# Two layer normalisations moved into the matmuls that follow them, and a new order of work in the turn

## The edit

x1 and x2 are transposed as they are. The mean is taken out of the weights instead: each row of `W0` and of the product `GT` of Wq and Wk is centred over the features, once, at the start. 1/std of the second block multiplies the matmul's result on VectorE (`rs[1]`, with mean_abs(w0) now inside `W0T`), that of the third goes into the softmax as the exponential's scale, with the row maximum multiplied by it. Stage T1 comes first in the turn, ahead of TB. VectorE does the scan and x3 ahead of the statistics of x1. GpSimd takes the power for the second block behind the cuts and ahead of that for the first, in the next turn.

```diff
@@ -33,7 +33,7 @@
 
 
 
-STAGES = ("TB", "TC", "DX", "MB", "QK", "T1", "F0", "W0", "UA", "TX", "UB", "WG", "VG", "T2", "SC",
+STAGES = ("T1", "TB", "TC", "DX", "MB", "QK", "F0", "W0", "UA", "TX", "UB", "WG", "VG", "T2", "SC",
           "TA", "GA", "WU", "WT", "O", "WD")
 NEW = {"TC", "TX", "VG", "GA", "TA"}
 MID = {"TB", "DX", "MB", "QK", "UA", "UB"}
...
@@ -583,11 +587,15 @@
                                                vaug[q][:, b, h, :], start=True, stop=True)
                             shut(mm, *half(b))
                     if stage in ("T1", "T2"):
+                        src = x1 if stage == "T1" else x2
                         for b in range(GB):
                             o = open_(stage, b)
-                            pe.wait_ge(nrm_ready[stage == "T2"], GB * z + b + 1)
+                            if stage == "T1":
+                                pe.wait_ge(x1_ready, z + 1)
+                            else:
+                                moved("F0", b)
                             for c in range(EC):
-                                mm = pe.transpose(o[:, c * P:(c + 1) * P], nrm[:, b, c * P:(c + 1) * P], ident[:, :])
+                                mm = pe.transpose(o[:, c * P:(c + 1) * P], src[:, b, c * P:(c + 1) * P], ident[:, :])
                             shut(mm, stage, b)
                     if stage == "F0":
                         for b in range(GB):
...
@@ -735,12 +743,6 @@
                     act.wait_ge(full[k], value)
                     return ps[k], clear[k]
 
-                def normalise(i, src, group, done):
-                    act.wait_ge(shift_ready[i], group + 1)
-                    for b in range(GB):
-                        act.activation(nrm[:, b, :], src[:, b, :], ACT.Identity, scale=rs[i][:, b:b + 1],
-                                       bias=shift[i][:, b:b + 1]).then_inc(done, 1)
-
                 def turned_copies(stage, dst):
                     for b in range(GB):
                         o, done = filled(stage, b)
...
@@ -761,8 +763,11 @@
                         o, done = filled(stage, i)
                         dst = (flat(W0T) if stage == "W0" else WGU[:, i, 0, :] if stage == "WG" else
                                WGU[:, i, 1, :] if stage == "WU" else flat(WD)[:, i * INNER:(i + 1) * INNER])
-                        act.activation(dst, o.bitcast(F16)[:, 0:(2 * E if stage == "W0" else INNER)],
-                                       ACT.Copy).then_inc(done, 1)
+                        if stage == "W0":
+                            act.activation(dst, o.bitcast(F16)[:, 0:2 * E], ACT.Identity,
+                                           scale=mean_abs[:, 0:1]).then_inc(done, 1)
+                        else:
+                            act.activation(dst, o.bitcast(F16)[:, 0:INNER], ACT.Copy).then_inc(done, 1)
 
                 def products_out(stage):
                     for b in range(GB):
...
@@ -780,7 +785,7 @@
                 weights = isinstance(m, int) and m == 0
                 starting = isinstance(n, int) and n == 0
                 if z is not None:
-                    normalise(1, x1, z, nrm_ready[0])
+                    turned_copies("T1", x1T)
                 if m is not None:
                     key_copy("TB", keyT[q][:, 1, :])
                 if n is not None:
...
@@ -792,8 +797,6 @@
                                        ACT.Exp).then_inc(done, 1)
                     o, done = filled("MB")
                     act.activation(thr[q][:, :], o[:, 0:16], ACT.Exp).then_inc(done, 1)
-                if z is not None:
-                    turned_copies("T1", x1T)
                 if weights:
                     weight_copies("W0")
                 if n is not None:
...
@@ -817,8 +820,6 @@
                     normalise_rows(y)
                 if n is not None:
                     vg_copy(0)
-                if z is not None:
-                    normalise(2, x2, z, nrm_ready[1])
                 if n is not None:
                     for b in range(1, GB):
                         vg_copy(b)
...
@@ -836,16 +837,19 @@
                     act.activation(glog[:, :, :], gexp[:, :, :], ACT.Ln, bias=1.0).then_inc(g_log, 1)
                 if starting:
                     o, done = filled("GT")
-                    act.activation(GT[:, :, :], o[:, :].rearrange("p (c n) -> p c n", c=2), ACT.Copy,
-                                   scale=1.0 / 16.0).then_inc(done, 1)
+                    act.wait_ge(gt_centred, 2)
+                    for f in range(EC):
+                        a = act.activation(GT[:, f, :], o[:, f * E:(f + 1) * E], ACT.Identity, scale=1.0 / 16.0,
+                                           bias=gt_mean[:, f:f + 1])
+                    a.then_inc(done, 1)
                 if y is not None:
                     scale_rows(y, (0, 1))
                 if z is not None:
+                    act.wait_ge(maxed, z + 1)
                     for b in range(GB):
                         o, done = filled("SC", b)
-                        act.wait_ge(maxed, GB * z + b + 1)
-                        act.activation(ew[:, b, :], o[:, 0:P], ACT.Exp, bias=negmax[:, b:b + 1],
-                                       accum_out=esum[:, b:b + 1]).then_inc(done, 1)
+                        act.activation(ew[:, b, :], o[:, 0:P], ACT.Exp, scale=rs[2][:, b:b + 1],
+                                       bias=negmax[:, b:b + 1], accum_out=esum[:, b:b + 1]).then_inc(done, 1)
                 if n is not None:
                     o, done = filled("GA")
                     act.activation(ncs[:, :], o[:, P:2 * P], ACT.Copy)
...
@@ -969,6 +973,8 @@
                 if m is not None:
                     cut(bank, 0)
                     cut(bank, 1)
+                if z is not None:
+                    power(1, z)
                 if n is not None:
                     power(0, n)
                     shifts(0, n)
...
@@ -980,7 +986,6 @@
                     scale_heads(1)
                 if z is not None:
                     power(2, z)
-                    shifts(2, z)
                 if m is not None:
                     scale_heads(2)
                     scale_heads(3)
...
@@ -993,9 +998,6 @@
                         mean = vg[r][:, b, E + 2 * NH:VG].unsqueeze(2).broadcast_to([P, NH, DH])
                         pool.tensor_tensor(vaug[p][:, b, :, 0:DH], cg[:, p, b, :].rearrange("p (h d) -> p h d", h=NH),
                                            mean, ALU.subtract).then_inc(vaug_ready, 1)
-                if m is not None:
-                    power(1, m)
-                    shifts(1, m)
                 if m is None and z is not None:
                     power(3, z)
                     shifts(3, z)
...
@@ -1088,7 +1090,15 @@
 
                 link(dve.tensor_scalar(w_raw[n], w_raw[n], mean_inv[:, n:n + 1], ROUND, ALU.mult, ALU.add))
                 link(dve.tensor_scalar(w_raw[n], w_raw[n], ROUND, 1.0, ALU.subtract, ALU.min))
-                dve.tensor_scalar(w_tern[n], w_raw[n], -1.0, None, ALU.max).then_inc(tern, 1)
+                if n > 0:
+                    dve.tensor_scalar(w_tern[n], w_raw[n], -1.0, None, ALU.max).then_inc(tern, 1)
+                    return
+                link(dve.tensor_scalar(w_raw[0], w_raw[0], -1.0, None, ALU.max))
+                link(dve.tensor_reduce(w0_mean[:, :], w_raw[0], AX.X, ALU.add, negate=True))
+                link(dve.tensor_scalar(w0_mean[:, :], w0_mean[:, :], 1.0 / E, None, ALU.mult))
+                for c in range(EC):
+                    turned_in = dve.tensor_scalar(w_tern[0][:, c, :], w_raw[0][:, c, :], w0_mean[:, c:c + 1], None, ALU.add)
+                turned_in.then_inc(tern, 1)
 
             def row_max(y, batches):
                 some = slice(batches[0], batches[-1] + 1)
...
@@ -1169,9 +1179,10 @@
                 if y is not None:
                     statistics(3, x3, y)
                 if z is not None:
+                    dve.wait_ge(rstd[1], z + 1)
                     for b in range(GB):
                         o, done = filled("F0", b)
-                        dve.scalar_tensor_tensor(out=x2[:, b, :], in0=o[:, 0:E], scalar=mean_abs[:, 0:1],
+                        dve.scalar_tensor_tensor(out=x2[:, b, :], in0=o[:, 0:E], scalar=rs[1][:, b:b + 1],
                                                  in1=x1[:, b, :], op0=ALU.mult, op1=ALU.add).then_inc(done, 1)
                     moved("F0", GB - 1)
                     statistics(2, x2, z)
...
@@ -1224,12 +1235,22 @@
                     dve.tensor_tensor(nlf[:, :, 0:24].rearrange("p b (k h) -> p b k h", h=NH),
                                       gneg[:, :, :].unsqueeze(2).broadcast_to(rep),
                                       glog[:, :, :].unsqueeze(2).broadcast_to(rep), ALU.add).then_inc(g_ready, 1)
+                if isinstance(n, int) and n == 0:
+                    o, _ = filled("GT")
```

(24 more changed lines are left out.)

## The program it belongs to

```python
x = x + mlstm_cell(LN(x), ctx, ctx, ...)                  # 4 heads of 64, gated
x = x + LN(x) @ q(w0).T * mean_abs(w0)                    # second normalisation
x = x + softmax(LN(x) @ Wq @ (ctx @ Wk).T / 16) @ (ctx @ Wv)   # third
x = x + bitlinear(silu(bitlinear(LN(x), w_gate)) * bitlinear(LN(x), w_up), w_down)
# bitlinear: rows rounded to 8 bits, ternary weights, inner size 1024
```

## Where the time went without the edit

| what | value |
|---|---|
| median of 3 runs | 742.34 us (741.15 to 743.35) |
| the profiled execution | 741.37 us, span 739.6 us |
| TensorE matmul | 672.4 us busy (91%) |
| VectorE | 614.0 us (83%) |
| ScalarE | 573.3 us (78%) |
| GpSimd | 393.9 us (53%) |
| ScalarE normalisations `nrm`, L741, x128 | 66.3 us busy, 592 ns each |
| GpSimd powers `rs`, L943, x64 | 65.2 us busy, 1019 ns each |
| one steady turn, from one group's `nrm` of x2 (200.52) to the next (229.91) | 29.4 us |

### Its profile

One profiled execution on the slowest core, in us unless ns is written; L12 is line 12 of the kernel. 1 busy time (PEld: TensorE's weight loads), 2 busy tenths in 40 slices (PEclk: granted clock), 3 DMA queues, 4 the chain that ended last, 5 costly groups with the idle time before them and its releaser, 6 DMA issues.

```text
span 739.6 us, 15689 instructions
## 1 busy us (share of the span) xinstructions
PE 672.4 (91%) x4942; PEld 521.3 (70%) x4942; DVE 614.0 (83%) x1632; ACT 573.3 (78%) x1298; POOL 393.9 (53%) x618
## 2 busy tenths in 40 slices
PE   4888998989999999999999999985799999999996
PEld 3677787877878778778788787773455666666664
DVE  4786788888888888888888888877499999999994
ACT  3457677878979888788788888874687888888985
POOL 2363554635645546456365464452056666666665
PEclk9979999999999999999999999988899999999999
DMA  8201012021220220212212201011414333333421
GB/s 288 84 1 58 30 58 86 16 87 43 72 88 22 93 71 31 86 44 73 86 35 81 84 17 58 21 38 57 147 37 128 89 112 103 104 109 110 119 76 58
DMA packets 72655, 55.48 MB, mean 75 GB/s; under 512 B 20093, under 2 KB 72318, under 8 KB 72582
## 3 DMA queue, kind: packets, MB, share of 16 engines
q1 hardware_dynamic: 64134, 50.37, 22.4%
q10 hardware_dynamic: 8448, 4.20, 1.9%
HBM read 29.39 MB, written 20.97 MB: 68 GB/s over the span
## 4 chain that ended last, share of the span: by engine, by line
PE 45%; DVE 27%; ACT 19%; POOL 4%; issue 3%; DMA 1%; DVEq 0%; POOLq 0%; ACTq 0%
PE bank L632 9%; PE bank L597 8%; ACT nrm L741 8%; PE bank L582 8%; DVE C L1306 5%; PE bank L458 5%; PE bank L649 4%; DVE hmax L1309 4%; ACT raw L701 4%; DVE st L1064 4%; PE bank L590 3%; DVE x L1241 3%; DVE hh L1237 2%; POOL rs L943 2%; PE bank L641 2%
## 5 line engine op out<-in xcount | busy, mean ns | idle before, releaser
L943 POOL TENSOR_TENSOR rs<-ve,minus_half 128x4 f32<-128x4 f32 x64 | 65.2, 1019 | 145.7 <-DVE ve L1070 145.4
L632 PE MATMUL bank<-WGU,fqT 128*128 128x512 bf16 x512 | 125.5, 383 | 6.1 <-DVEq L1283 2.7
L741 ACT ACTIVATE nrm<-x,shift,rs 128x256 f32<-128x256 f32 x128 | 66.3, 592 | 38.7 <-POOL shift L950 38.7
L632 PEld LDWEIGHTS bank<-WGU,fqT 128*128 128x128 bf16 x512 | 48.1, 98 | 60.4 <-DVE C L1306 18.3
L1306 DVE SCALAR_TENSOR_TENSOR C<-bank,fback,D 128x1024 f32<-128x1024 f32 x64 | 82.1, 1283 | 9.5 <-ACT D L874 6.1
L874 ACT ACTIVATE D<-bank,fback 128x1024 f32<-128x1024 f32 x64 | 71.2, 1112 | 18.0 <-PE bank L632 18.0
L1309 DVE TENSOR_REDUCE hmax<-C 128x1 f32<-128x1024 f32 x64 | 78.1, 1220 | 2.2
L878 ACT ACTIVATE fhT<-bank 128x1024 f16<-128x1024 f16 x64 | 65.5, 1023 | 17.7 <-PE bank L641 16.7
L958 POOL TENSOR_SCALAR_AFFINE_SELECT D<-D 128x512 f32<-128x512 f32 x64 | 38.4, 634 | 72.4 <-ACT D L791 72.4
L552 PE MATMUL bank<-WX,qcT 128*128 128x268 f32 x256 | 74.8, 416 | 0.0
L1016 POOL TENSOR_SCALAR wtmp<-C,hscale 128x1024 f32<-128x1024 f32 x64 | 71.6, 1118 | 0.1
(11 more groups left out here) (176 smaller groups left out, 1600.7 us busy)
## 6 DMA issues: line engine op xcount, KB each, us to landing
out_dram<-x SPq DMA_DIRECT2D x32, 512.0 KB, 3.2
xg<-in_x_dram SPq DMA_DIRECT2D x16, 512.0 KB, 3.9
cg<-in_ctx_dram SPq DMA_DIRECT2D x16, 512.0 KB, 4.6
rows_q<-fq ACTq DMA_DIRECT2D x16, 256.0 KB, 2.3
xg<-out_dram SPq DMA_DIRECT2D x8, 512.0 KB, 4.7
cg<-out_dram SPq DMA_DIRECT2D x8, 512.0 KB, 4.7
raw<-in_L_ffn_w_gate_dram SPq DMA_DIRECT2D x1, 1024.0 KB, 8.8
x<-in_L_ffn_w_up_dram SPq DMA_DIRECT2D x1, 1024.0 KB, 11.3
```

The lines of the kernel that those rows point to most:

```text
L632: mm = pe.matmul(ps[k + half], fqT[:, s, c, :], WGU[:, c, which, half * 512:(half + 1) * 512], start=(c == 0), stop=(c == EC - 1))
L741: act.activation(nrm[:, b, :], src[:, b, :], ACT.Identity, scale=rs[i][:, b:b + 1], bias=shift[i][:, b:b + 1]).then_inc(done, 1)
L943: pool.tensor_tensor(rs[i][:, :], ve[i][:, :], minus_half[:, 0:GB], ALU.pow).then_inc(rstd[i], 1)
```

## A guess before measuring

TensorE was taken to set the pace in grouped turns, the normalisations once the pipeline runs out. From 742.3 us, 10 us off for 14 turns, 10 off for the tail, 1.5 added at the start: 724 us, range 713 to 733.

## On the chip

The edit saved 3.2% of the run time.

The changed kernel took 718.4 us (717.06 to 719.09) against 742.11 us of the kernel before; the ratio of the two is 0.9677 with a 95% interval of 0.9665 to 0.9689. It is faster by 23.7 us. The profiled execution took 718.54 us, its span is 716.8 us.

A forecast was written before the change was run, and what follows sets the result against it.

The forecast's parts named there:

- the grouped turns: The repeated turns of the first phase, where TensorE sets the pace: 0.7 us gained a turn, over 14 turns 10 us.
- T1 at the head fills TensorE's waits: Head of each turn: T1 occupies TensorE while scan and third sum finish; waits of 0.71 and 0.59 us go, 1.3 us gained.
- The turn's gain, 0.7 us: Each grouped turn: 1.3 us of waits removed, less about 0.6 us of new waiting by VG, leaves 0.7 us.
- the wait ahead of VG: Chain from exponentials to VG: GpSimd's second-block power, 1.02 us, goes ahead of the next group's first; VG waits about 0.6 us.
- Fourteen like turns: Grouped turns: the gain of 0.7 us a turn was taken over 14 turns, giving 10 us.
- The tail, 10 us: Where the pipeline runs out: statistics run beside transposes and matmuls, 4 + 4 us, and about 2 for the previous turn's T2.
- The start, 1.5 us lost: Start of the kernel: centring the two weights costs 1.5 us.
- The way to the other side: Strongest case for a slower kernel: TensorE delayed each turn, the tail giving back little, 746 us; slower had chance 0.04.
- the power and the maxima: In that slower case, power before the first normalisation and maxima multiplied after all four delay TensorE 1.3 and 0.9 us a turn.

## Looking back

### Why the prediction was right, and which of its terms were off

**What was forecast and what came.** The forecast was 724 us, from 742.3 us, in a range of 713 to 733; measured were 718.4 us. The direction holds and so does the range; the gain is 23.7 us where 18 were forecast. It was made up of 10 us in the grouped turns, 10 us where the pipeline runs out, and 1.5 us lost at the start; measured were 16.7, 6.1 and a gain of 0.5. So the total came close in part because two terms were off in opposite directions. (Stages of TensorE by name: O, the last product of the third block, which VectorE adds into x3; T1 and T2, the transposes of x1 and x2; DX and QK, products of the cell; TB, a product for the keys; TC, the transposes of the context; SC and WT, the scores and the transposes of the softmax weights; VG and GA, values and gates of the next group.)

**The main cause.** The gain has two parts, and the second needs the first. With the folding alone, both moves of order undone, the kernel took 726.5 us: 15 of the 24 us. The rest comes from the scan and x3 going ahead of the statistics of x1, which frees the banks of O before TensorE comes round to them: with this move added and T1 still behind QK the kernel took 717.4 us, 9 us less, and the steady turn went from 29.21 to 28.51 us. It can be had only because the folding has taken the statistics off the way to the transposes: the same move in the kernel before made it 825.67 us, since the normalised rows of x1 came 4 us later and the copies behind them held QK up for 5.42 us.

**T1 at the head fills TensorE's waits: wrong as a cause.** The forecast said that T1 at the head would fill the time while scan and x3 finish, and that the waits of 0.71 us (DX) and 0.59 us (QK) would go. Both went. But with T1 alone put back behind QK the kernel took 717.4 us, as the changed kernel, and DX waited for nothing. The early scan took away the one, the missing normalised rows ahead of ScalarE's copies the other. At the head T1 is even a risk: with T1 there and the statistics back ahead of the scan, TB waited 1.60 us for a bank and the kernel took 741.94 us, no faster than before.

**The turn's gain, 0.7 us: 0.93 measured.** The mis-sized term is the wait ahead of VG, forecast at 0.6 us; the trace shows 0.16 us. Its reason was right: GpSimd's power for the second block, 1.0 us, ahead of that for the next group's first. With that power moved behind it, the turn fell from 28.46 to 28.06 us and the kernel took 713.04 us. So the true price was 0.4 us a turn, and the 0.6 us were 0.2 too many. A second small term was not in the sum: the exponentials wait until all four maxima are scaled, and the transposes behind them are spread out; from the first WT to O it takes 1.26 us, where it took 0.96. That is read from the traces; no run took it by itself.

**Fourteen like turns: wrong for the first of them.** The forecast multiplied one turn's gain. Eleven steady turns gave 10.8 us, but the two ahead of them gave 5.9 us by themselves. In the kernel before, these two took 31.2 us each instead of 29.4, and the windows of the first show why (columns: PE, PEld, DVE, ACT, POOL busy, then the granted clock):

```profile
90.00:95.00 5.00, 3.36 (x39) 2.20 (x39) 4.57 (x15) 3.55 (x8) 1.26 (x3) 1.00 0.27 95
95.00:100.00 5.00, 5.00 (x43) 4.58 (x41) 3.67 (x12) 3.31 (x10) 3.78 (x7) 0.66 0.58 180
```

TensorE waited 1.05 us for a bank and 0.59 us for copies, was busy for 3.36 of 5 us, and in the next 5 us the granted clock was 0.66, part of them at 1.2 instead of 2.4 GHz. The 32 matmuls of QK took 3.43 us there. The same two windows of the kernel with the folding alone:

```profile
90.00:95.00 5.00, 4.24 (x64) 3.44 (x63) 4.63 (x17) 3.72 (x8) 1.57 (x3) 1.00 0.32 105
95.00:100.00 5.00, 5.00 (x30) 4.47 (x31) 4.82 (x16) 2.83 (x8) 3.90 (x7) 1.00 0.35 108
```

One wait is gone, 0.76 us is left, the clock stays at full rate, and the two turns take 29.1 and 29.2 us. The second turn of the kernel before runs like the first: waits of 1.05 and 0.60 us, then 0.66 between 125 and 130 us. But the third has the same two waits, ahead of DX at 155.55 and of QK at 157.09, and keeps the full clock:

```profile
150.00:155.00 5.00, 4.50 (x20) 2.90 (x20) 4.61 (x20) 2.77 (x8) 1.45 (x3) 1.00 0.33 105
155.00:160.00 5.00, 3.85 (x62) 3.49 (x62) 3.41 (x14) 4.82 (x13) 1.92 (x4) 1.00 0.44 133
```

Its QK takes 2.13 us and the turn 29.73. So of the 1.8 us that the first two turns took above a steady one, 1.5 go with the slower clock and 0.3 with the longer wait. The waits are then not enough to bring the clock down; what else decides it stays open. It also differs between executions of one kernel: those of the kernel before took 739.4 us at a mean clock of 0.979 and 743.5 us at 0.967. About 3 of the 5.9 us are this clock's, and against an execution that keeps it up they are not gained. The Trainium skill, page "TensorE: Matmul & The Clock Gate", section "What's actually happening", says that a gate lets through the full clock or a part of it, by how busy TensorE has been recently. The first two pairs of windows agree: the clock fell behind the idler stretch and stayed up behind the busier one. The third turn is no clear case for it: in the 7 us from 150 on TensorE was busy for 5.45 us, in the 7 us from 88 on for 5.36 us, and only the latter was followed by a lower clock. The later turns of the kernel before had waits of 0.71 and 0.59 us and kept the full clock (1.00 from 200 to 240 us), so their gain has no part of the clock in it.

**The tail, 10 us: 6.1 measured.** The statistics are off the way to T1 and T2, as forecast; that part holds. What the sum left out is what else stood at that place. The matmuls of SC waited 2.19 and 2.04 us for T2's copies, which stood behind the row normalisations of the last block. With these moved behind the copies the kernel took 717.88 us, the same: the wait went on to the exponentials, 4.52 us instead of 2.56. The row maxima and scalings of the last block on VectorE and ScalarE stand there as well. The clock moved its cost about: at 0.61 in the last 16 us the last O took 3.68 us where it took 1.97 before, while the last F0, which multiplies by w0, took 3.69 us where it took 5.51. Over the whole tail the granted clock is 0.84 in both kernels, so it does not account for the missing 4 us. The rows are the reason that the traces point to; no run took them out of the way altogether.

**The start, 1.5 us lost: the cost is there, the sum hides it.** TC of the second turn starts at 31.82 instead of 29.82 us. Of these 2.0 us, the centring of the weights' product accounts for 0.7 us of wait ahead of the matmul that uses it; 1.2 us had been lost before it, in VG of the first turn, whose matmuls ran slower in this execution and which the change does not touch. The centring of w0 costs VectorE about 1.5 us more (three operations between 32.40 and 33.94 us), and in the second turn GA waits 2.27 us for VectorE, where it waited 0.55. By the first O all of this is made up, and the kernel is 0.5 us ahead (86.93 against 87.41).

**The way to the other side** named the power and the maxima as costs of 1.3 and 0.9 us a turn. The power's was 0.4; the 0.3 us from WT to O is the most that the traces show of the maxima's. Its 746 us are also not what its words say: they come out only with the 1.3 us gained set off and the tail's 10 us kept (742.3 + 14 x 0.9 - 10 + 1.5), while the words let the tail give little back.

### What to carry to other kernels

Where an accumulator bank goes round between engines, the operation that empties it is on TensorE's path, and work that only feeds a later step should stand behind it: four statistics ahead of x3 cost 0.75 us a turn here, and 1.9 us once the rotation had put the wait ahead of an earlier stage. Folding a normalisation into its neighbours is worth less for the operations that it saves (2.7 us in eleven steady turns) than for the order that it allows, and for the ends of a pipeline, where each step is waited for. Multiply a turn's gain only by the turns that look like it: the first and the last have other waits, and here another clock.

### What the runs showed of the hardware

- A wait shown as idle time can understate what it costs. The trace shows 0.16 us idle ahead of VG, but the matmuls on either side of it started 0.32 us closer without it, and the turn became 0.4 us shorter.
- The granted clock can fall behind waits that are short beside a turn, but need not. Idle times of 1.05 and 0.6 us, the second ending 1.5 us after the first, were followed by 5 us at 0.66 in two turns and by the full clock in a third; after a wait of 0.76 us alone it stayed at 1.00. The turns with the fall took 31.2 us, the one without it 29.73. With waits of 5.4 us it was 0.90 to 0.91 over stretches of 100 us, and 0.923 instead of 0.97 over the execution.
- With T1 at the head and the statistics ahead of the scan, TB waited 1.60 us, and TC followed it with no wait of its own. The Trainium skill, page "TensorE: Matmul & The Clock Gate", section "Step-by-step: what each phase is for", says that "The MATMULs themselves stay in program order". The trace does not speak against it, but is no test of it, since TC's banks come free behind TB's.
- GpSimd's power is dear for its size: 1.0 us for 128x4 values and 2.96 us for 128x16, beside 0.20 us for a multiplication of 128x4 on the same engine.
- Four runs of one kernel, that with the late power, fall into two pairs: 714.59 and 714.57 us at a mean clock of 0.977, 710.5 and 711.52 us at 0.983 and 0.984. A spread of 3 to 4 us goes with the clock there.
